# Two pairs of heads at a time in three attention steps, half pieces of a weight split, other PSUM banks for one product, and some copies on another engine

### Which function is being tuned?

```python
x = x + xattn(ctx, layernorm(x), mask)   # x (4,256,256), ctx (4,4096,256), 16 heads of 64, key mask
x = x + linear_attn(layernorm(x))
y = layernorm(x)
for i in range(6):                        # the local layers
    qkv = shift_tokens(y) @ Wqkv[i]       # 256 -> 3 * 1024; q and k normalized, scaled, rotated
    sim = q_window @ k_look.T * 8         # 16 heads, windows of 64, each looks one window back
    out = softmax(sim, masked) @ v_look
    y = out @ Wo[i] + y
    n = layernorm(shift_tokens(y)) * g + b
    a, gate = split(n @ W1[i] + b1[i])
    y = (a * gelu(gate)) @ W2[i] + b2[i] + y
return x + y
```

### What was edited?

- Cross attention: `weigh` and the copy of its output take two pairs at a time. The transposed probabilities have a ring of four buffers instead of two, and ScalarE copies those of pairs 0 to 3, VectorE those of 4 to 7. The four value projections go to four banks, of which two are those of the scores, and the next chunk's first scores wait for them. Buffers of the first steps are released early to make room, and `no_bias` is gone.
- Local layers: `scores` and `out` take two pairs at a time. The weights are split in twelve half pieces instead of six. The lists of TensorE, ScalarE and VectorE are reordered.

```diff
+    RING = 4
+    ON_ACT = 4
...
-                keys(u, inT_parts, lambda j: pe.wait_ge(v_done, u - 4 + 4 * j))
+                keys(u, inT_parts, lambda j: pe.wait_ge(v_done, u - 12 + 4 * j))
...
+                if pair == 0:
+                    pe.wait_ge(v_done, u)
...
-                    if j >= 2:
-                        pe.wait_ge(v_done, u + 4 * (j - 1))
...
+                            ins = pe.matmul(ps[:, VALUES[j], :], src[:, x, kk, t * P:(t + 1) * P],
...
-            def weigh(u, pair, turn):
-                if pair == 0:
...
+                pe.wait_ge(pT_done, u + 4 * (g + 1))
+                pe.wait_ge(oT_done, u + (4 * (g - 1) if g >= 2 else 0))
+                for pair in (2 * g, 2 * g + 1):
+                    at = (pair % 2) * T
+                    for t in range(KT):
+                        for i in range(2):
+                            ins = pe.matmul(ps[i * DH:(i + 1) * DH, OUT + g % 2, at:at + T],
+                                            v[:, t, (2 * pair + i) * DH:(2 * pair + i + 1) * DH],
+                                            probT[:, pair % RING, t, i * T:(i + 1) * T], start=t == 0, stop=t == KT - 1)
+                ins.then_inc(o_full, 4)
...
-                for pair in range(PAIRS):
-                    turn_probs(last, pair)
-                    if pair % 2 == 0:
-                        scores(u, pair)
-                        scores(u, pair + 1)
-                    if pair:
-                        weigh(last, pair - 1, turn)
-                weigh(last, PAIRS - 1, turn)
+                for g in range(4):
+                    turn_probs(last, 2 * g)
+                    scores(u, 2 * g)
+                    scores(u, 2 * g + 1)
+                    turn_probs(last, 2 * g + 1)
+                    if g:
+                        weigh(last, g - 1, turn)
+                weigh(last, 3, turn)
...
+            def probs_out(u, pair):
+
+                for t in range(KT):
+                    act.wait_ge(pT_full, u + 2 * pair + t + 1)
+                    act.activation(probT[:, pair % RING, t, :], ps[:, TURN + t, :], ACT.Copy).then_inc(pT_done, 1)
...
+                for pair in range(ON_ACT):
+                    probs_out(last, pair)
                 act.wait_ge(x_full, turn * 2)
-                for pair in range(3):
-                    output_out(last, pair)
+                output_out(last, 0)
                 drops(u, 0)
-                for pair in range(4):
-                    exps(u, pair)
-                    output_out(last, pair + 3)
-                output_out(last, PAIRS - 1)
+                exps(u, 0)
+                exps(u, 1)
+                output_out(last, 1)
+                exps(u, 2)
+                exps(u, 3)
+                output_out(last, 2)
+                output_out(last, 3)
                 drops(u, 1)
                 for pair in range(4, PAIRS):
                     exps(u, pair)
...
+                if pair < ON_ACT:
+                    dve.wait_ge(pT_full, u + 2 * pair + 2)
+                    return
+                dve.wait_ge(pT_done, u + 2 * ON_ACT)
+                dve.wait_ge(o_full, u + 4 * ((pair - RING) // 2 + 1))
                 for t in range(KT):
                     dve.wait_ge(pT_full, u + 2 * pair + t + 1)
-                    dve.tensor_copy(probT[:, pair % 2, t, :], ps[:, TURN + t, :]).then_inc(pT_done, 1)
+                    dve.tensor_copy(probT[:, pair % RING, t, :], ps[:, TURN + t, :]).then_inc(pT_done, 1)
...
-    PIECES = 6
+    PIECES = 12
...
+        def piece(h):
+
+            c, kk = divmod(h, KD)
+            return kk, slice(c * 512, (c + 1) * 512)
...
-        def score_bank(pair, e):
-
-            return (2 if pair % 2 else 4) + e
+        def score_at(pair, e, t):
+
+            bank, col = (2 if pair // 2 % 2 else 4) + e, (pair % 2) * T + t * P
+            return bank, slice(col, col + P)
...
+            def scores(a, g):
+
+                if g < 2:
+                    pe.wait_ge(q_done, a + 4 * (g + 3))
+                    pe.wait_ge(k_done, a + 4 * (g + 3))
...
+                for pair in (2 * g, 2 * g + 1):
+                    for t in range(TT):
+                        for n in range(2):
...
+                ins.then_inc(s_full, 4)
...
+            def out(a, L, b, g):
+
+                pe.wait_ge(pT_done, a + 4 * (g + 1))
+                pe.wait_ge(o_done, a + 4 * g)
+                if g == 0:
...
+                for pair in (2 * g, 2 * g + 1):
+                    at = (pair % 2) * T
...
+                ins.then_inc(o_full, 4)
...
                 turn_qk(a)
+                scores(a, 0)
                 if ahead:
                     project(n, nb, 0)
-                scores(a, 0)
                 scores(a, 1)
                 if ahead:
                     project(n, nb, 1)
+                    project(n, nb, 2)
+                turn_probs(a, 0)
+                if ahead:
+                    project(n, nb, 3)
+                    project(n, nb, 4)
                 scores(a, 2)
-                if ahead:
-                    project(n, nb, 2)
-                    project(n, nb, 3)
+                turn_probs(a, 1)
+                if ahead:
+                    project(n, nb, 5)
+                    project(n, nb, 6)
                 scores(a, 3)
-                turn_probs(a, 0)
-                scores(a, 4)
-                if ahead:
-                    project(n, nb, 4)
-                scores(a, 5)
+                turn_probs(a, 2)
+                if ahead:
+                    project(n, nb, 7)
+                    project(n, nb, 8)
                 out(a, L, b, 0)
                 if ahead:
-                    project(n, nb, 5)
-                turn_probs(a, 1)
-                scores(a, 6)
-                if ahead:
-                    project(n, nb, 6)
-                scores(a, 7)
-                out(a, L, b, 1)
-                if ahead:
-                    project(n, nb, 7)
-                turn_probs(a, 2)
-                if ahead:
-                    project(n, nb, 8)
+                    project(n, nb, 9)
+                    project(n, nb, 10)
                 turn_probs(a, 3)
-                out(a, L, b, 2)
-                if ahead:
-                    project(n, nb, 9)
-                turn_probs(a, 4)
-                out(a, L, b, 3)
-                if ahead:
-                    project(n, nb, 10)
-                turn_probs(a, 5)
-                out(a, L, b, 4)
                 if ahead:
                     project(n, nb, 11)
                 if ffn:
                     turn_xn(f, ahead)
-                out(a, L, b, 5)
+                out(a, L, b, 1)
+                turn_probs(a, 4)
                 if turn:
                     turn_x(L + U * (b + 2), (b + 2) % B)
+                if ffn:
+                    widen(f, fb, 0, turn)
+                turn_probs(a, 5)
+                if ffn:
+                    widen(f, fb, 1, turn)
+                out(a, L, b, 2)
                 turn_probs(a, 6)
                 if ffn:
-                    widen(f, fb, 0, turn)
-                    widen(f, fb, 1, turn)
+                    widen(f, fb, 2, turn)
                 turn_probs(a, 7)
-                out(a, L, b, 6)
-                if ffn:
-                    widen(f, fb, 2, turn)
-                out(a, L, b, 7)
                 if ffn:
                     widen(f, fb, 3, turn)
+                out(a, L, b, 3)
+                if ffn:
                     widen(f, fb, 4, turn)
                     widen(f, fb, 5, turn)
                 project_out(a, b)
...
-                act.wait_ge(o_full, a + 2 * max(pair - 1, 0))
+                act.wait_ge(o_full, a + 4 * (pair // 2))
...
+            def o_out(a, g):
+                if g == 0:
+                    act.wait_ge(y_full, a)
+                act.wait_ge(o_full, a + 4 * (g + 1))
+                act.activation(oT[:, 2 * g:2 * g + 2, :], ps[:, OUT, :].rearrange("p (i t) -> p i t", i=2), ACT.Copy)\
+                    .then_inc(o_done, 4)
...
+                o_out(a, 0)
+                if ahead:
+                    qkv_out(n, nb, 10)
                 probs_out(a, 3)
-                if ahead:
-                    squares(n, 1)
-                probs_out(a, 4)
-                if ahead:
-                    qkv_out(n, nb, 9)
-                    qkv_out(n, nb, 10)
-                exps(a, 7)
-                probs_out(a, 5)
                 if ahead:
                     qkv_out(n, nb, 11)
                 if ffn:
                     xn_out(f, L if b else L - LAYER, fb)
+                if split:
+                    weights_high(L + LAYER, 0)
+                probs_out(a, 4)
                 if turn:
                     x_out(L + U * (b + 2))
+                exps(a, 7)
+                probs_out(a, 5)
+                if split:
+                    weights_high(L + LAYER, 1)
                 if ffn:
                     gates(f, 0)
                 probs_out(a, 6)
```

(194 more changed lines are left out.)

140 lines of the change are left out of this document (52 added, 88 removed).

### Where does the old version spend its time?

One profiled execution on the slowest core, in us unless ns is written; L12 is line 12 of the kernel. 1 busy time (PEld: TensorE's weight loads), 2 busy tenths in 40 slices (PEclk: granted clock), 3 DMA queues, 4 the chain that ended last, 5 costly groups with the idle time before them and its releaser, 6 DMA issues.

```text
span 2384.6 us, 50086 instructions
## 1 busy us (share of the span) xinstructions
PE 2184.0 (92%) x16354; PEld 1719.9 (72%) x16354; DVE 1808.5 (76%) x5019; ACT 1269.0 (53%) x3808; POOL 471.2 (20%) x274
## 2 busy tenths in 40 slices
PE   4899999999997757899999999999999999999986
PEld 3677777777775436677788778877887788777775
DVE  5887786786783558888888878887888788888872
ACT  1655455355452016566666656665666566666651
POOL 2111101101100013222222222232223222322210
PEclk9999999999998878999999999999999999999998
DMA  3000000000000300010111011111111111111000
GB/s 108 6 10 1 6 10 1 6 10 1 16 13 9 132 0 10 21 49 20 30 52 53 20 32 48 48 30 32 47 48 30 31 48 48 30 30 48 12 12 20
DMA packets 47111, 70.18 MB, mean 29 GB/s; under 512 B 9078, under 2 KB 33828, under 8 KB 46628
## 3 DMA queue, kind: packets, MB, share of 16 engines
q1 hardware_dynamic: 44516, 62.34, 8.5%
q10 hardware_dynamic: 2368, 4.98, 0.6%
HBM read 50.54 MB, written 1.05 MB: 22 GB/s over the span
## 4 chain that ended last, share of the span: by engine, by line
PE 51%; DVE 5%; issue 3%; ACT 2%; DMA 0%; DVEq 0%; SPq 0%; POOL 0%; ACTq 0%; POOLq 0%
PE ps_loc L1511 15%; PE ps_loc L1613 9%; PE ps_loc L1584 7%; PE ps_loc L1573 5%; PE ps_loc L1623 4%; PE ps_loc L1548 4%; PE ps_loc L1559 3%; PE ps_loc L1530 3%; DVE prob_loc L1978 1%; DVE w_low L1905 1%; ACT prob_loc L1763 1%; DVE norm L1913 1%; PE ps_loc L1494 1%; DVE qk L1951 0%; PE ps_loc L1595 0%
## 5 line engine op out<-in xcount | busy, mean ns | idle before, releaser
L1511 PE MATMUL ps_loc<-w_high,xT 128*128 128x512 f32 x1152 | 391.8, 421 | 5.8 <-DVE w_low L1905 4.3
L2218 POOL TENSOR_TENSOR rnorm<-norm_floor,half_loc 128x32 f32<-128x32 f32 x48 | 283.7, 5910 | 308.2 <-DVE norm_floor L1916 252.4
L1763 ACT ACTIVATE prob_loc<-prob_loc,top_loc 128x128 f32<-128x128 f32 x768 | 297.9, 393 | 23.7 <-DVE top_loc L1978 20.8
L636 ACT ACTIVATE prob<-prob,new_top 128x256 f32<-128x256 f32 x512 | 252.2, 496 | 0.0
L1613 PE MATMUL ps_loc<-xnT_loc,w 128*128 128x256 f32 (+1 forms) x1056 | 246.3, 386 | 1.2 <-ACT xnT_loc L1783 1.2
L1978 DVE CUSTOM_DVE_ANT_0 prob_loc<-ps_loc,const,rnorm 128x128 f32<-128x128 f32 x768 | 220.7, 344 | 33.9 <-PE ps_loc L1548 31.9
L1511 PEld LDWEIGHTS ps_loc<-w_high,xT 128*128 128x128 f32 x1152 | 198.9, 190 | 61.8 <-issue 17.9
L1511 PE MATMUL ps_loc<-w_low,xT 128*128 128x512 f32 x576 | 230.0, 399 | 0.0
L1613 PEld LDWEIGHTS ps_loc<-xnT_loc,w 128*128 128x128 f32 (+1 forms) x1056 | 194.6, 190 | 30.5 <-ACT xnT_loc L1783 1.8
L1755 ACT ACTIVATE qT_loc<-ps_loc 128x512 f32<-128x512 f32 x96 | 57.4, 598 | 291.6 <-PE ps_loc L1530 291.6
L827 DVE COPY probT<-ps_cross 128x512 f32<-128x512 f32 x256 | 164.6, 684 | 38.8 <-PE ps_cross L454 36.9
(11 more groups left out here) (183 smaller groups left out, 4615.1 us busy)
## 6 DMA issues: line engine op xcount, KB each, us to landing
w_raw<-in_ffn_Wqkv_dram SPq DMA_DIRECT2D x24, 512.0 KB, 5.7
v_mid<-v_loc SPq DMA_DIRECT2D x48, 256.0 KB, 3.6
w_raw<-in_ffn_Wqkv_dram SPq DMA_DIRECT2D x24, 256.0 KB, 3.9
wo<-in_ffn_Wo_dram SPq DMA_DIRECT2D x24, 256.0 KB, 3.7
w<-in_ffn_W_dram SPq DMA_DIRECT2D x12, 341.0 KB, 4.0
w<-in_ffn_W_dram SPq DMA_DIRECT2D x6, 640.0 KB, 5.0
ctx_raw<-in_ctx_dram SPq DMA_DIRECT2D x12, 256.0 KB, 2.7
w<-in_ffn_W_dram SPq DMA_DIRECT2D x12, 256.0 KB
```

The source lines that it names most:

```text
L636: ins = act.activation(prob[:, t, h, :], prob[:, t, h, :], ACT.Exp, bias=new_top[:, t, h:h + 1], scale=-1.0, accum_out=chunk_sum[:, t, h:h ...
L1511: ins = pe.matmul(ps[:, DENSE + j % 2, :], xT[:, px, kk, t * P:(t + 1) * P], wqkv[pw][:, kk, col:col + 512], start=kk == 0 and n == 0, sto ...
L1763: ins = act.activation(pr, pr, ACT.Exp, bias=top[:, h, t:t + 1], scale=-1.0, accum_out=total[:, h, t:t + 1])
L2218: pool.tensor_tensor(rnorm[:, b % 2, t, :], norm2_floor[:, :], half[:, :], ALU.pow).then_inc(rnorm_done, 8)
```

### How fast was the old version?

| | before |
|---|---|
| median of 3 runs | 2387.75 us (2385.07 to 2388.38) |
| the profiled execution's own time | 2386.39 us |
| its span | 2384.6 us |
| mean granted TensorE clock | 0.969 of full speed |
| TensorE matmuls busy | 2184.0 us (92%) |
| VectorE busy | 1808.5 us (76%) |
| ScalarE busy | 1269.0 us (53%) |
| GpSimd busy | 471.2 us (20%) |

### What happened to the run time?

Change in run time: -3.8%.

The kernel after takes 2296.96 us (median of 4 runs, 2295.63 to 2298.07) against 2388.07 us before; the ratio is 0.962 (95% interval 0.9606 to 0.9634), 91 us less. The forecast of 2352 us (2318 to 2392) had the direction and much too small a gain.

The account below looks back on a forecast made before the run. TensorE's list was taken to bound the kernel where the change acts. 2387.75 − 37 − 12 + 12 = 2351 us with only the doubled wait, 2363 with all; predicted 2352 us, range 2318 to 2392.

Parts of the forecast that it names:

- That TensorE's list bounds the local layers: Local layers: TensorE busy 294.6 of 300 us, with VectorE at 246 and ScalarE at 188; it loses changes of kind, not long waits.
- The price of a change from one kind of matmul to another: Local layers: nine fewer changes of matmul kind per slot, at 0.17 us in 24 slots, save 37 us on TensorE's path.
- What was counted: Local layers: runs of one kind of matmul in a full slot, about 39 before and 30 after, from the two lists.
- New waits of 12 us, perhaps 24, in the local layers: Local layers: TensorE's 12.5 us of waits for copies double, plus 12 us from shorter stretches between last pairs; 24 us back.
- 12 us from the cross stage: Cross stage: the 9.9 us wait at the value projections, with those of the same kind around it, gives 12 us off.
- The way to the slower side: Local slot ends: copy, output, share chain waits 3 us in 23 slots, 69 us, making 2408 us; slower by over 0.2%: 0.12.

### Why was the prediction wrong: right mechanism, half its size, and waits with the wrong sign?

The main cause of the 91 us (2388.07 to 2296.96 us) is that TensorE visits the 64-wide tiles of the local scores and outputs less often, in 191 unbroken runs instead of 355, in an order that keeps the other engines ahead of it. From start to start, projections, scores, transposed probabilities and outputs of the local layers lost 65.2 us together, 6 to 7 of it waits inside runs; TensorE's other waits there lost some 12 us, and the cross stage 13.3 us. With the pairing alone, in the old order, the four lost 49.4 us, 0.30 us for each of the 164 such runs, or visits, fewer. The other 15.8 us came with the new lists, 10.7 of them in the projections, which stand in 162 unbroken runs instead of 231. When 69 narrow visits were put back into the kernel after, with nothing else added, scores and projections grew by 26.9 us, 0.39 us a visit, and with a new wait the kernel took 47.4 us more. The order is needed as well: with the pairing alone the kernel took 2380.17 us, only 8 us less than before, because TensorE waited 39.1 us more. What the new order would give without the pairing, and what the half pieces of the weights cost or give, no run shows.

The Trainium skill, "TensorEngine Tiling (Array Packing)", section Key Properties, says that "Changing tiling mode (not just tile) drains the TensorE". These runs agree that such a change costs time, with 0.39 us per visit to 64-wide tiles against 0.11 us per run that was added between matmuls of one tile shape; a drain itself is not seen in them.

Step by step:

- **That TensorE's list bounds the local layers, and that its changes of kind are what can be saved:** right for the larger part. In one stretch TensorE was busy 294.6 of 300 us before and did 6% more matmuls in the same time after. But its waits, 77.0 us in the local layers, held some 18 us as well.
- **The price of a change from one kind of matmul to another, 0.17 us, in nine changes per slot, 37 us in all:** this is the step that failed most. The term measured 65 us, or 59 without the waits inside runs. The 0.17 us came from two groups of scores (1.03 us for two pairs, 0.60 us for one, from their start to the start of the next projection), which holds only the fixed part between the start of the scores and the start of the next projection. The way in (0.32 us from the last low product, at 1341.24, to the scores, at 1341.56, for 0.23 inside a run) and the slower first products behind (0.57 us from 1342.16 to 1342.73, for 0.47 later) were in the same timeline and left out:

```profile
1340.54 0.39 PE L1511 MATMUL ps_loc<-w_low,xT 128*128 128x512 f32 x1
1340.77 0.63 PE L1511 MATMUL ps_loc<-w_high,xT 128*128 128x512 f32 x2
1341.24 0.40 PE L1511 MATMUL ps_loc<-w_low,xT 128*128 128x512 f32 x1
...
1342.73 0.40 PE L1511 MATMUL ps_loc<-w_low,xT 128*128 128x512 f32 x1
```

With them one visit is 0.79 us for one pair and 1.24 us for two, some 0.34 us beyond the work.
- **What was counted:** runs of one kind, whatever their tile. Nine fewer per slot was right as a count (8.7 measured), but it puts one price on two things. Cutting the transposed probabilities in two, which adds 69 runs of equal tile shape, cost 0.11 us a run, where a narrow visit cost 0.39 us; most of what was saved is at the borders of the tile. The transposed probabilities lost 17.6 us without one run fewer: 144 of 190 were followed at once by scores or outputs before, and 5 of 191 after.
- **New waits of 12 us, perhaps 24, in the local layers:** wrong in sign; TensorE's waits there fell from 77.0 to 59.1 us. One of its reasons was misread: it held that the exponentials of the last pair now stand ahead of the copy of pair 5 on ScalarE, but they stood there before the change too. That outputs need two pairs' copies was a sound reason, and in the old order the size would have been too small: with the pairing alone TensorE waited 39.1 us more, mostly for ScalarE's copies, which gave back four fifths of the 49.4 us that its groups had saved. What I missed is that the reordered lists are the other half of the change, after which TensorE waits 57 us less than with the pairing alone (116.1 to 59.1 us). The lost step was to charge the new dependences to the old spacing.
- **12 us from the cross stage:** right in size (13.3 us in the traces, 14.8 us when the old stage was put back alone), partly for another reason. The waits at the value projections did go (9.9 us to 3.2), but the weighted values, two pairs at a time, also lost 12.8 us (130.9 to 118.1 us from start to start), and the transposed probabilities (133.5 to 138.9 us) and new waits on ScalarE's copies took some back. That ScalarE took four pairs' copies cost TensorE 4.0 us of waits.
- **The way to the slower side, a chain at the end of each slot worth 69 us:** it did not come. In the kernel after, the outputs wait 2.1 us in all for the copies of the transposed probabilities. In the old order a slower kernel was met, by another wait: with the pairing and two changes in ScalarE's list it took 2395.89 us, 0.35% more than before, and the transposes of x waited 27.5 us for the copy of the last value projection.

Net, of a miss of 55 us (2352 to 2297), 28 us are in the term of the changes of kind (65 for 37) and some 24 us in the local waits: 12 forecast as loss, and 12 found as gain, which is the 18 us less the 6 to 7 that lie inside runs and are in the 65.2 us already. The forecast was in the right direction with a mechanism that holds, but neither of these two terms was.

### What carries over to other kernels?

Where TensorE is busy all the time, busy isn't the same as at its peak: list its runs from start to start, and price a whole visit (way in, work, way out, first matmuls behind) before one side of it. Count changes of tile shape before changes of kind, and look at what follows small 128-wide work such as transposes: with a narrow group right behind them they took 0.56 us, between 128-wide matmuls 0.39 us (no run isolates this). Grouping makes the consumer need two results at once, so it pays in full only with lists that make both ready: pairing was worth 8 us in the old order, and pairing and new lists together took 75 us from the local layers.

### What was not expected of the hardware?

- A visit to 64 x 64 tiles among 128 x 128 matmuls costs 0.39 us beyond its work (69 visits added); a cut made by transposes on the 128 x 128 tile, put between projections, 0.11 us.
- The 128 x 64 outputs of one pair take 0.60 us from their start to the next run, those of two pairs 1.05 us; the second pair is 0.45 us, so a quarter of a single group's 0.60 us is a fixed part.
- The page counts nearly all of that as busy: busy time fell by 66 us with the same matmuls, and its share of the span stood at 92% before and after, with 91 us between the two kernels.
